# Mixture of experts on eight cores: affinity rows through a DRAM scratch, one-hots turned by DMA, outputs scaled on ScalarE

### Which function is being tuned?

```python
logits = jnp.einsum('bsd,ed->bse', x, gate_w)
affinity = jnp.transpose(jax.nn.softmax(logits, axis=-1), (0, 2, 1))
gating, idx = jax.lax.top_k(affinity, k)            # k = 128 of S = 512, E = 8
x_in = x[bidx, idx]
h = silu(einsum('bekd,eid->beki', x_in, w_gate)) * einsum('bekd,eid->beki', x_in, w_up)
x_e = jnp.einsum('beki,edi->bekd', h, w_down)
out = jnp.zeros_like(x).at[bidx, idx].add(gating[..., None] * x_e)
...
x = x + ga * attention(h1)
x = x + gb * out
```

### What was edited?

The affinities of all experts are turned as float32 rows by four transposes, copied by ScalarE, stored to a DRAM scratch and loaded back six times, one expert at a time, broadcast over 128 partitions into SBUF. VectorE reads them from there. The one-hots are turned by four DMA transposes for each expert, in SyncE's queue, into four rotating buffers; a one-hot buffer is written again only when its transposes have landed. The load of an expert's weights stands between the transposes in the same queue. ScalarE, not VectorE, scales y. The sum of the gatings moves from bank 5 to bank 0, and the last gate and up pieces from bank 0 to bank 6.

```diff
-PIECES = [((0, IT, 3, 4),)] * (E - 1) + [((0, IT // 2, 3, 4), (IT // 2, IT, 0, 2))]
+PIECES = [((0, IT, 3, 4),)] * (E - 1) + [((0, IT // 2, 3, 4), (IT // 2, IT, 6, 2))]
...
+TURNED_KEPT = 4
...
-        own_parts = sb("own_parts", [E * PARTS, E], BF16)
-        aff_rows = sb("aff_rows", [E * PARTS, S], BF16)
+        aff_rows = sb("aff_rows", [E, S])
+        aff_wide = sb("aff_wide", [128, E - EARLY, S])
+        aff_kept = nc.dram_tensor("aff_kept", (E, S), F32, kind="Internal").ap()
...
-        onehot_t = sb("onehot_t", [128, 2, S], BF16)
+        onehot_t = sb("onehot_t", [128, TURNED_KEPT, S], BF16)
...
@@ block.sync
-            for n in range(N_UNITS, E * WEIGHT_PIECES):
-                sp.wait_ge(gathered, n - N_UNITS + 1)
-                load_piece(n)
+            sp.wait_ge(aff_rows_ready, 1)
+            sp.dma_start(aff_kept, aff_rows[:, :]).then_inc(aff_stored, 16)
+            sp.wait_ge(aff_stored, 16)
+            for e in range(EARLY, E):
+                sp.dma_start(aff_wide[:, e - EARLY, :], aff_kept[e:e + 1, :].broadcast_to([128, S])).then_inc(in_aff[e - EARLY], 16)
+            for e in range(E):
+                sp.wait_ge(onehot_ready, T * (e + 1))
+                if e >= TURNED_KEPT:
+                    sp.wait_ge(scattered, e - TURNED_KEPT + 1)
+                for t in range(T):
+                    sp.dma_start(onehot_t[:, e % TURNED_KEPT, t * 128:(t + 1) * 128], onehot[:, e % 2, t, :],
+                                 transpose=True).then_inc(turned[e], 16)
+                if N_UNITS + e < E * WEIGHT_PIECES:
+                    sp.wait_ge(gathered, e + 1)
+                    load_piece(N_UNITS + e)
...
@@ block.scalar
-                act.wait_ge(onehot_turned, e + 1)
+
+            def scale_output(e):
+                act.wait_ge(down_done, e + 1)
+                act.wait_ge(gating_ready, e + 1)
                 if e >= 2:
-                    act.wait_ge(scattered, e - 1)
-                turned_to = onehot_t[:, e % 2, :] if e < E - 1 else onehot_last[:, :]
-                act.copy(turned_to, bank[:, 6, 0:S // 2].bitcast(BF16)).then_inc(onehot_t_ready, 1)
-
-            act.wait_ge(parts_turned, 1)
-            act.copy(aff_rows[:, :], bank[0:E * PARTS, 6, 0:S // 2].bitcast(BF16)).then_inc(aff_rows_ready, 1)
+
+                    act.wait_ge(y_steps, 4 * (e - 1))
+                act.activation(y[:, e % 2, :], bank[:, 5, 0:HALF], ACT.Copy, scale=gating[:, e, :]).then_inc(y_ready_e, 1)
+
+            act.wait_ge(rows_turned, 1)
+            act.copy(aff_rows[:, :], bank[0:E, 6, 0:S]).then_inc(aff_rows_ready, 1)
...
+                if e == E - 1:
+                    act.wait_ge(turned[E - 1], 16 * T)
+                    act.copy(onehot_last[:, :], onehot_t[:, (E - 1) % TURNED_KEPT, :]).then_inc(last_ready, 1)
                 if e + 1 < E:
                     take_gathered(e + 1)
+                scale_output(e)
...
@@ block.tensor
-                    last = pe.matmul(bank[:, 0, :], own_parts[:, e:e + 1].to_broadcast([E * PARTS, 128]),
-                                     aff_rows[:, :], start=True, stop=True)
...
+            def turn_rows():
+
                 for t in range(T):
-                    last = pe.transpose(bank[0:E * PARTS, 6, t * 64:(t + 1) * 64].bitcast(BF16),
-                                        aff_parts[:, t, :, :].rearrange("p e n -> p (e n)"), ident_b[:, :])
-                last.then_inc(parts_turned, 1)
+                    last = pe.transpose(bank[0:E, 6, t * 128:(t + 1) * 128], affinity[:, t, :], ident)
+                last.then_inc(rows_turned, 1)
...
-                turned = bank[:, 6, 0:S // 2].bitcast(BF16)
-                for t in range(T):
-                    last = pe.transpose(turned[:, t * 128:(t + 1) * 128], onehot[:, e % 2, t, :], ident_b[:, :])
-                last.then_inc(onehot_turned, 1)
...
-            warm_up(3, 3)
+            turn_rows()
+            warm_up(2, 3)
             count(0)
-            turn_parts()
+            warm_up(2, 3)
             gather(0)
...
-                if e + 2 < E:
-                    spread_affinity(e + 2)
...
@@ block.vector
             def rank_tokens(e):
 
-                dve.wait_ge(aff_spread, e + 1)
-                if e >= 2:
-                    dve.wait_ge(counted, e - 1)
+                dve.wait_ge(in_aff[e - EARLY], 16)
+                dve.wait_ge(counted, e - 1)
...
@@ place_tokens
                 if e >= 2:
 
                     dve.wait_ge(gating_summed, e - 1)
+                    dve.wait_ge(turned[e - 2], 16 * T)
```

More of the change, by code:

```diff
@@ L266, in build @@
         xn2_ready, xpart1, xrest, xpart2, xpart3 = (sem(n) for n in ("xn2_ready", "xpart1", "xrest", "xpart2", "xpart3"))
-        apart, own_steps, parts_turned, aff_rows_ready, y_steps = (sem(n) for n in (
-            "apart", "own_steps", "parts_turned", "aff_rows_ready", "y_steps"))
+        apart, rows_turned, aff_rows_ready, aff_stored, y_steps = (sem(n) for n in (
+            "apart", "rows_turned", "aff_rows_ready", "aff_stored", "y_steps"))
+        in_aff = [sem(f"in_aff{e}") for e in range(EARLY, E)]
+        turned = [sem(f"turned{e}") for e in range(E)]
         aff_spread, beats_ready, counted, rank_steps, onehot_ready = (sem(n) for n in (
@@ L272, in build @@
             "early_spread", "early_beats", "early_fixed", "early_below"))
-        gathered, onehot_turned, gating_summed, gating_ready, x_exp_ready, onehot_t_ready = (sem(n) for n in (
-            "gathered", "onehot_turned", "gating_summed", "gating_ready", "x_exp_ready", "onehot_t_ready"))
+        gathered, gating_summed, gating_ready, x_exp_ready, last_ready = (sem(n) for n in (
+            "gathered", "gating_summed", "gating_ready", "x_exp_ready", "last_ready"))
         gate_full, up_full, silu_done, inner_done = (sem(n) for n in (
@@ L363, in _ @@
             pool.memset(later[:, :], 1.0).then_inc(consts, 1)
-            pool.memset(own_parts[:, :], 1.0).then_inc(own_steps, 1)
             pool.wait_ge(consts, 3)
@@ L373, in _ @@
                                    ALU.pow).then_inc(rstd_ready, 1)
[L375 to L380, removed]
             def rotate_late(which):
@@ L960, in _, with spread_last @@
             keep_warm(4)
[L962 to L970, removed]
-                    last = pe.matmul(bank[:, 0, :], own_parts[:, e:e + 1].to_broadcast([E * PARTS, 128]),
-                                     aff_rows[:, :], start=True, stop=True)
-                last.then_inc(aff_spread, 1)
-            def turn_parts():
-                pe.wait_ge(apart, 4)
+            def spread_last(e):
+                pe.transpose(bank[:, LAST_IN[e], 0:128],
+                             affinity[:, T - 1, e:e + 1].to_broadcast([128, 128]), ident).then_inc(aff_spread, 1)
+            def turn_rows():
                 for t in range(T):
-                    last = pe.transpose(bank[0:E * PARTS, 6, t * 64:(t + 1) * 64].bitcast(BF16),
-                                        aff_parts[:, t, :, :].rearrange("p e n -> p (e n)"), ident_b[:, :])
-                last.then_inc(parts_turned, 1)
+                    last = pe.transpose(bank[0:E, 6, t * 128:(t + 1) * 128], affinity[:, t, :], ident)
+                last.then_inc(rows_turned, 1)
             def count(e):
@@ L1012, in gather @@
                 last.then_inc(gathered, 1)
[L1013 to L1016, removed]
-                turned = bank[:, 6, 0:S // 2].bitcast(BF16)
-                for t in range(T):
-                    last = pe.transpose(turned[:, t * 128:(t + 1) * 128], onehot[:, e % 2, t, :], ident_b[:, :])
-                last.then_inc(onehot_turned, 1)
+                if e == 0:
+                    pe.wait_ge(apart, 4)
                 if e:
                     pe.wait_ge(gating_ready, e)
-                if e >= 2:
-                    pe.wait_ge(y_ready_e, e - 1)
                 for t in range(T):
-                    last = pe.matmul(bank[:, 5, HALF:HALF + PARTS], onehot[:, e % 2, t, :],
+                    last = pe.matmul(bank[:, 0, 0:PARTS], onehot[:, e % 2, t, :],
                                      aff_parts[:, t, e, :], start=(t == 0), stop=(t == T - 1))
@@ L1065, in scatter @@
             def scatter(e):
-                pe.wait_ge(onehot_t_ready, e + 1)
                 if e < E - 1:
+                    pe.wait_ge(turned[e], 16 * T)
                     pe.wait_ge(y_steps, 4 * e + 4)
-                    terms = [(y_parts[:, e % 2, n, :], onehot_t[:, e % 2, :]) for n in range(PARTS)]
+                    terms = [(y_parts[:, e % 2, n, :], onehot_t[:, e % TURNED_KEPT, :]) for n in range(PARTS)]
                 else:
+                    pe.wait_ge(last_ready, 1)
                     pe.wait_ge(y_ready_e, E)
@@ L1083, in _ @@
             pe.wait_ge(aff_ready, 3)
-            spread_affinity(0)
-            spread_affinity(1)
-            warm_up(3, 3)
+            spread_last(0)
+            spread_last(1)
+            turn_rows()
+            warm_up(2, 3)
```

(14 more changed lines are left out.)

### What does the profiler show before the change?

How to read it: one execution, slowest core, us unless ns; L and a number is a source line. 1 busy time by engine, 2 the same in 40 slices (tenths; PEclk the granted TensorE clock), 3 DMA queues, 4 the chain that set the end, 5 groups by cost and what they waited for, 6 DMA issues and landing times.

```text
span 108.7 us, 4000 instructions; the slowest of 8 cores (107.8 to 108.7 us)
## 1 busy us (share of the span) xinstructions
PE 97.2 (89%) x1611; PEld 81.1 (75%) x1611; DVE 77.0 (71%) x267; ACT 53.1 (49%) x122; POOL 35.7 (33%) x90
## 2 busy tenths in 40 slices
PE   0659999999999999999997969799999999999980
PEld 0628688876887788788895525698989999899950
DVE  4953749899895985485082885969888797888241
ACT  4550829267017676668996437525143243432600
POOL 6150071973401913012259554001230403314210
PEclk9999999999999999999999999999999999999999
DMA  3884000004030084432452200034041330000001
GB/s 66 191 227 146 0 0 6 3 6 114 18 115 6 0 236 116 140 100 58 139 149 71 108 0 0 7 120 121 9 121 11 115 117 4 6 0 0 6 3 48
DMA packets 3762, 7.34 MB, mean 68 GB/s; under 512 B 544, under 2 KB 1056, under 8 KB 3744
## 3 DMA queue, kind: packets, MB, share of 16 engines
q1 hardware_dynamic: 3600, 7.07, 23.2%
q10 hardware_dynamic: 144, 0.01, 0.1%
HBM read 6.95 MB, written 0.13 MB: 65 GB/s over the span
## 4 chain that ended last, share of the span: by engine, by line
PE 73%; DVE 10%; DMA 6%; issue 3%; ACT 2%; POOL 2%; SPq 1%; DVEq 0%; POOLq 0%
PE bank L730 10%; PE bank L748 9%; PE bank L1046 7%; PE bank L1037 7%; PE bank L710 6%; DMA attn_sb<-in_attn_w 6%; PE bank L805 6%; PE bank L1009 4%; PE bank L1060 3%; PE bank L734 3%; PE bank L1076 3%; DVE maxima L1195 3%; DVE beats L1337 2%; PE bank L677 2%; PE bank L971 2%
## 5 line engine op out<-in xcount | busy, mean ns | idle before, releaser
L1195 DVE TENSOR_REDUCE maxima<-bank 128x1 f32<-128x384 f32 (+3 forms) x44 | 25.4, 633 | 6.3 <-PE bank L734 6.3
L549 ACT ACTIVATE probs<-bank 128x512 f32<-128x512 f32 (+1 forms) x44 | 21.2, 566 | 10.5 <-PE bank L748 10.4
L422 POOL TENSOR_SCALAR_AFFINE_SELECT probs<-probs 128x512 f32<-128x512 f32 x15 | 9.3, 635 | 22.0 <-ACT probs L549 20.1
L730 PE MATMUL bank<-k_sets,q_pairs 32*128 32x256 f32 (+3 forms) x128 | 13.8, 464 | 0.1
L748 PE MATMUL bank<-q_pairs,k_sets 32*128 32x128 f32 x320 | 13.4, 285 | 0.0
L748 PEld LDWEIGHTS bank<-q_pairs,k_sets 32*128 32x128 f32 x320 | 11.5, 186 | 0.8 <-issue 0.8
L1337 DVE SCALAR_TENSOR_TENSOR beats<-bank,affinity,later 128x512 bf16<-128x512 f32 (+3 forms) x24 | 11.7, 546 | 0.0
L805 PE MATMUL bank<-probs,v_sb 128*32 128x128 f32 x320 | 10.0, 274 | 0.8 <-POOL probs L412 0.8
L499 POOL CAST y_parts<-y 128x64 bf16<-128x64 f32 x7 | 1.7, 236 | 27.1 <-DVE y L1388 27.1
L650 ACT ACTIVATE x_exp<-bank,modulate 128x128 f32<-128x128 f32 x8 | 3.7, 458 | 12.1 <-PE bank L1009 12.1
L1037 PE MATMUL bank<-x_exp,weights 128*128 128x128 f32 x64 | 9.2, 287 | 0.3 <-ACT x_exp L650 0.3
(11 more groups left out here) (160 smaller groups left out, 175.7 us busy)
## 6 DMA issues: line engine op xcount, KB each, us to landing
weights<-in_expert_w SPq DMA_DIRECT2D x16, 320.0 KB, 3.1
rope_sb<-in_rope SPq DMA_DIRECT2D x2, 256.0 KB, 6.8
x_sb<-in_x SPq DMA_DIRECT2D x1, 256.0 KB, 2.8
attn_sb<-in_attn_w SPq DMA_DIRECT2D x1, 256.0 KB, 6.5
wmod_sb<-in_wmod SPq DMA_DIRECT2D x1, 256.0 KB, 6.9
wmod_sb<-in_wmod SPq DMA_DIRECT2D x1, 128.0 KB, 3.1
attn_sb<-in_attn_w SPq DMA_DIRECT2D x1, 128.0 KB, 6.7
out_x<-result SPq DMA_DIRECT2D x1, 128.0 KB, 1.7
```

The source lines that it names most:

```text
L422: last = pool.affine_select(out=w, in_=w, compare_op=ALU.is_ge, fill=0.0, base=0, pattern=[[0, RT], [1, 128]], channel_multiplier=-1)
L549: act.activation(probs[:, slot_of(u), i, 0:width(u)], bank[:, bank_of("exp", u, i), 0:width(u)], ACT.Exp, scale=SCALE).then_inc(free[bank_ ...
L730: last = pe.matmul(at[:, n, :], q_pairs[rt, j // 2, t * 128:(t + 1) * 128], k_sets[rt, j, 0:128 * (t + 1)], start=(n == 0), stop=False)
L1195: dve.tensor_reduce(to, scores, AX.X, ALU.max).then_inc(free[bank_of("max", u, i)], 1)
```

### How long did it take before?

| | |
|---|---|
| median of 3 runs | 110.17 us (110.12 to 110.2) |
| profiled execution, its own time | 110.39 us |
| its span on the slowest core | 108.7 us (cores 107.8 to 108.7) |
| TensorE busy | 97.2 us, 89% |
| VectorE busy | 77.0 us, 71% |
| ScalarE busy | 53.1 us, 49% |
| GpSimd busy | 35.7 us, 33% |
| TensorE's share of the chain that ended last | 73% |
| granted TensorE clock | 0.998 to 1.0 of full speed |

### What happened to the run time?

Change in run time: +16.1%.

The changed kernel takes 128.22 us (median, 127.16 to 128.4) against 110.19 us: ratio 1.161, 95% interval 1.157 to 1.165, so 18.0 us slower. TensorE's busy time hardly moved (97.8 us against 97.2, part of it at a lower clock), its share of the span fell from 89% to 78%. The span of the slowest core is 125.2 us.

The account below looks back on a forecast made before the run. The prediction took TensorE's unbroken matmul chain, 4.61 us per expert, as the bound. From 110.17 us it took 2.8 saved and added 3.6 for one wait: about 110.9 us, range 108.0 to 116.5, slower at 0.57.

Parts of the forecast that it names:

- The step that failed: After the first wait, two periods (8 us) should hide an expert's four DMA transposes, whose own cost no row shows.
- The tail of the forecast: If four transposes take more than a period, every expert pays, and 116 us is easily reached.
- TensorE's savings: Turning one-hots (0.22 us) and spreading affinities (0.32 us) leave TensorE's chain, 0.54 us per expert; 2.8 us removed in all.
- beats and count nearly level: With y's scaling moved to ScalarE, VectorE's beats end barely ahead of TensorE's count.
- The broadcast rows: A store (1.7 us) and a 256 KB load (2.8 us) bring expert 2's rows by about 73.2 us; VectorE wants them at 73.44.
- The first one-hots: Behind six loads, expert 0's one-hots are turned only at 79 to 80 us; TensorE loses about 3.6 us, once.

### Why was the prediction wrong?

It forecast 110.9 us, a little slower, within 108.0 to 116.5. The direction was right; 128.22 us lies far outside.

**The main cause.** Each DMA transpose holds SyncE's queue for 1.23 us, and the change issues 32 of them, four for each expert. With five loads of weights in the same queue an expert needs 4.9 to 5.5 us there, more than the 4.61 us of a period in which TensorE was the limit before; VectorE may not write the one-hots of expert e+2 until those of expert e have been turned and landed, so every engine falls in with the queue. With TensorE turning the one-hots again and all the rest of the change kept, the kernel took 113.82 us: the DMA transposes are 14.4 of the 18.0 us. It is the number of instructions that costs: with one transpose for each expert in place of four, the same bytes moved, the changed kernel took 117.08 us, 11.1 us less. In the kernel before, 32 transposes by themselves made 110.5 us into 125.91, and 8 of them, for the same bytes, into 110.76.

**The step that failed** said that after the first wait two periods, 8 us, would hide the four transposes of an expert, whose cost no row showed; the sum put them at nothing. It compared the landing time of one expert with two periods, where the throughput of the queue had to be compared with one. The landing is short (2.5 us, median). What counts is 4 x 1.23 = 4.92 us per expert against a period of about 4.1 us. The tail of the forecast named just this case (four transposes take more than a period and every expert pays), but sized it too small: it put 116 us there and ended the range at 116.5. In the kernel before, with nothing else changed, it cost 15.4 us.

The Trainium skill, page "Advanced Engine Details and Errata", section "X-Bar Transpose (TRN2)", says that transposing DMAs are as fast as regular ones. In landing this case's traces come near that and do not settle it, for the sizes differ: 2.5 us for a transpose of 32 KB and 2.9 us for one of 128 KB, against 3.3 us for a load of 320 KB of weights and 1.7 us for the store of 128 KB of the result. In the time that the issuing queue is held they do not agree: 1.23 us against mostly 0.43 to 0.59 us for a load. The Trainium skill, page "DMA: Bandwidth & Descriptors", section "Rules for kernel authors", advises to coalesce many small transfers into one; the 11.1 us above agree.

**TensorE's savings: nearly right.** The forecast took the turning of the one-hots (0.22 us) and the spreading of the affinities (0.32 us) off TensorE's period of 4.61 us, which gives 4.07. In the changed kernel with one transpose for each expert the period was 4.17 us, 0.44 less than before. In the kernel before with only the turning moved, to one DMA transpose for each expert, it was 4.57, only 0.04 less, since VectorE's beats (the comparisons of affinities) then came after TensorE was ready to count them, and the count took 0.40 us of the chain in place of 0.23. It took 0.40 us in the changed kernel with one transpose for each expert too, where VectorE no longer scaled y. The forecast had called beats and count nearly level, and yet counted the whole saving.

**The broadcast rows: late on most cores.** It expected expert 2's rows at 73.2 us, with the 2.8 us that one 256 KB load alone had needed. On the slowest core they came at 76.2, after 7.2 us, with six loads in flight and the DMA engines 98% busy from 72 to 79 us, and VectorE waited 3.7 us; on the other cores it could start between 72.6 and 76.1. In the changed kernel this made no difference, for the one-hots of expert 2 waited for the transposes of expert 0 on every core, the one with its rows at 72.6 too. It shows once the DMA transposes are undone: 113.82 us, 3.1% slower than before, with a period of 4.24 us on a core at full clock. Cores with rows by 74.2 us took 106.1 to 107.5 us there, cores with rows at 76 us 112, and about half of that difference came through a lower clock. ScalarE scaled y in that kernel too, and its share was not measured by itself.

**The first one-hots: right, for part of the reason.** The transposes of expert 0 were to land at 79 to 80 us behind the loads; VectorE went on with the one-hots of expert 2 at 81.0 (80.9 to 82.5 on the eight cores). In the changed kernel both the loads and the four issues (6.3 us) stood in the way. With a single transpose in place of the four it still landed at 82.9, so the loads alone suffice for that wait.

**The clock: left out.** Before the change, TensorE's granted clock was 1.00 from 66 us on. In the changed kernel it was 0.52 from 79 to 84 us, right after a stretch of 7 us in which TensorE was busy for 2.9, and the 40 slices show two more falls behind waits, the last just before the end. With one transpose for each expert, one such fall cost 1.9 us (4.70 us for pieces of 2.76).

The terms of the changed kernel with one transpose for each expert add up: expert 2's gathering 6.1 us late, plus 1.9 us for the clock, less 2.2 us for the shorter periods, is 5.8 us; its chain ends 5.9 us later than before. Of the 6.6 us between it and the kernel before, the round trip and ScalarE's scaling make 3.3 without any DMA transposes, and eight DMA transposes without the round trip 0.3; the remaining 3.0 come only when both stand in one queue. The wait of 10.3 us for the first transpose, issued right behind the six loads, points to their order, but another order was not tried.

### What carries over to other kernels?

Work moved from an engine to a DMA queue is still work of an instruction stream: count the issues per round, multiply by the time that one holds the queue (here 1.23 us for a DMA transpose, mostly 0.43 to 0.59 us for a load), and compare this with the period, before asking whether the landing can be hidden. One DMA transpose over [128, 512] gave what four over [128, 128] gave, in the same 1.2 us of the queue. With six loads issued together, even the first can be as late as the bytes of all: it landed after 3.6 us on one core and after 7.2 us on another, and the slowest core sets the time. Time saved on the engine that sets the pace is worth only the distance to the next one, here 0.04 of 0.22 us in the kernel before.

### What did the runs show of the hardware?

- The queue is held 1.23 us by a DMA transpose of 32 KB and 1.20 us by one of 128 KB (medians). A few took longer, up to 4.1 us; what held them up was not tested.
- A transpose of 128 KB landed in 2.4 to 4.1 us without the broadcast loads, and in 8.9 to 10.3 us, over the eight cores, behind 1.5 MB of loads issued in the 3 us ahead of it.
- The first of six 256 KB broadcast loads issued together landed after 3.6 us on one core and after 7.2 us on another of the same execution.
- A longer wait can cost TensorE a second time. In one execution the rows landed at 74.0 us on one core, which kept full clock, and at 76.2 us on another, whose clock fell to 0.52 for 5.3 us: 107.4 against 112.0 us.
